# Graph-attention kernel on one core: the 4 MB matrix W is loaded behind weight tiles 24 to 27, and VectorE's eight products of it stand behind its last transpose

## The chip, the core and the metric

The kernel runs on one core of a Trainium2 chip. The metric is the device time of one execution in microseconds. Lower is better.

## The reference

96 nodes with 1024 features pass through two graph layers, each followed by a residual and a layer norm. The first is masked attention with 16 heads and seven dense 1024 x 1024 matrices. The second is a graph attention with one matrix W and a vector a of 2048 numbers. All is in fp32.

```python
q, k, v = x @ wq.T + bq, x @ wk.T + bk, x @ wv.T + bv
q2, k2, v2 = heads(q @ wiq.T + biq), heads(k @ wik.T + bik), heads(v @ wiv.T + biv)
scores = einsum('hnd,hmd->hnm', q2, k2) / 8 + mask        # mask from the edges' types
o = einsum('hnm,hmd->hnd', softmax(scores), v2)
x = layernorm(x + o @ wo.T + bo)
h = x @ W                                                  # second layer
al, ar = h @ a[:1024], h @ a[1024:]
e = exp(-leaky_relu(al[src] + ar[dst], 0.1))
h2 = segment_sum(e * h[dst], src) / (segment_sum(e, src) + 1e-5)
out = layernorm(x + elu(h2))
```

## The kernel before, in words

Everything is written out by hand, one program for each engine, with semaphores between them; nothing is reordered by a scheduler, so each engine and each DMA queue works strictly in the order of the code.

**The weight stream.** The seven matrices are cut into 28 tiles of 256 rows (1 MB each): tiles 0 to 3 are wq, 4 to 7 wk, 8 to 11 wiq, 12 to 15 wik, 16 to 19 wv, 20 to 23 wiv, 24 to 27 wo. A tile is loaded into one of six `raw` slots, half of it by SyncE's queue and half by ScalarE's (`load_bands`, L249). VectorE transposes it into one of six `wt` slots with two instructions (`transpose_tile`, L542), and TensorE multiplies from there. The load of tile n waits for the transposes of tile n - 6 (L253), and those wait for TensorE's use of tile n - 12 (L548). A tile of wo comes as four DMAs of 128 KB on each queue, all others as two of 256 KB.

**The loads of W.** `load` (L279) issues a tile, and then, where the tile stands in `GAT_W_AFTER` (L57), a quarter of W (256 of its columns, all rows) into `gat_w_sb`: two DMAs of 256 KB on each queue. So a number in that table says behind which tile's load a quarter stands in both queues. ScalarE's DMAs stand between its other work: it issues tile n + 6 behind the evacuation of tile n (L472 to L474), tile 26 between its first two groups of exponentials, and tile 27 behind the second (L488 to L491).

**What reads W.** Ahead of the second layer's matmuls the kernel forms W a for both halves of a. GpSimd makes eight products of W with the right half, each followed by a step of a running sum of W's rows (`wa_prod`, `wsum`, L375 to L389), and it waits for all four quarters first. ScalarE adds each product up (`add_up`, L443); from the third product on, GpSimd waits for the sum of two products before. VectorE makes eight products with the left half and sums each in the same instruction (`products_with_a`, L632).

**ScalarE between the layers (L492 to L502).** In this order: it copies the transposed probabilities of banks 0 and 2 out of PSUM, evacuates the first half of v2, takes the exponentials of banks 1 and 3, runs `add_up` 0 to 2, copies the transposed probabilities of banks 1 and 3 (L498), runs `add_up` 3, evacuates the second half of v2 (L500), and runs `add_up` 4 to 7.

**TensorE between the layers (L958 to L981, L1017 to L1036).** It waits for L498 before the first part of the output projection (`project(0, 0, ...)`, L942), and for L500 before it mixes heads 8 to 15 (L919). Then it runs the rest of the projection through tiles 24 to 27, with the transposition of the mixed heads (L927) in it. `graph_products` (L987) opens the second layer: it waits for all of W, for VectorE's eight products, for six of ScalarE's sums and for four of the residual chunks yT, which VectorE writes in `residual_1` (L664).

**VectorE's order before** is the loop over tiles (L675) with small steps behind named tiles, then L723 to L735: `divide_mix` (L648) scales the mixed heads, `evacuate_oT` (L654) brings their transposition to SBUF.

Of the kernel before, what the change touches and what calls it, by code (L numbers as in the profile page):

```python
# [30 lines left out]
def build(nc, x, src, dst, edge_type_5, etw, wq, bq, wk, bk, wv, bv, wiq, biq, wik, bik, wiv, biv, wo, bo,  # L31
# [10 lines left out]
    EC = 32  # L42
    EP = src.shape[0] // EC
    EG = 4
# [9 lines left out]
    T_WQ, T_WK, T_WIQ, T_WIK, T_WV, T_WIV, T_WO = [TPM * m for m in range(7)]  # L54
    BANDED_OUT = (T_WQ, T_WK, T_WV, T_WO)

    GAT_W_AFTER = (15, 17, 19, 21)  # L57

    BANK_ORDER = (0, 2, 1, 3)

# [10 lines left out]
    with ctx:  # L71
# [6 lines left out]
        def sem(name):  # L78
            return ctx.enter_context(nc.semaphore(name))
# [58 lines left out]
        def as_hot(t):  # L138
# [34 lines left out]
        gat_w_in = [sem(f"gat_w_in{g}") for g in range(4)]  # L173
        gat_a_in, out_done = sem("gat_a_in"), sem("out_done")
# [10 lines left out]
        keys_psum, keys_compared, src_hot_ready, dst_hot_ready, val_ready = (  # L185
            sem("keys_psum"), sem("keys_compared"), sem("src_hot_ready"), sem("dst_hot_ready"), sem("val_ready"))
# [28 lines left out]
        def col(c, w=1, p=N):  # L215
            return small[0:p, c:c + w]
# [32 lines left out]
        def load_bands(queue, tile, bands):  # L249

            m, slot, rows = matrix_of(tile), tile % NRAW, tile_rows(tile)
            if tile >= NRAW:
                queue.wait_ge(wt_ready, 2 * (tile - NRAW + 1))  # L253
            for a in bands:
                to = raw[32 * a:32 * a + 32, slot, :].rearrange("p (c i) -> p c i", c=8)
                if m == T_WO:
                    for g in range(2):
                        i0 = 512 * g + 128 * a
                        queue.dma_start(to[:, :, 128 * g:128 * g + 128], rows[:, :, i0:i0 + 128]  # L259
                                        ).then_inc(raw_in[slot], 16)  # L260
                else:
                    queue.dma_start(to, rows[:, :, 256 * a:256 * a + 256]).then_inc(raw_in[slot], 16)
# [9 lines left out]
        def load_gat_w(queue, g, bands):  # L272

            gw = gat_w.rearrange("(a k b) n -> a b k n", a=4, k=KC)
            cols = slice(TR * g, TR * g + TR)
            for a in bands:
                queue.dma_start(w_cols[32 * a:32 * a + 32, :, cols], gw[a, :, :, cols]).then_inc(gat_w_in[g], 16)

        def load(queue, tile, bands):  # L279

            load_bands(queue, tile, bands)
            if tile in GAT_W_AFTER:
                load_gat_w(queue, GAT_W_AFTER.index(tile), bands)

# [247 lines left out]
        def _(dve):  # L532
            links = [0]

            def link(ins):
                links[0] += 1
                ins.then_inc(dve_chain, 1)
                dve.wait_ge(dve_chain, links[0])
# [3 lines left out]
            def transpose_tile(tile):  # L542
                m, slot, to = matrix_of(tile), tile % NRAW, tile % NWT
                arrived[slot] += 0 if tile < HALVED_LOADS else 128 if m == T_WO else 64
                if arrived[slot]:
                    dve.wait_ge(raw_in[slot], arrived[slot])
                if tile >= NWT:
                    dve.wait_ge(tile_done, tile - NWT + 1)  # L548
                for j in range(2):
                    if tile < HALVED_LOADS:  # L550
                        dve.wait_ge(first_in[tile][j], 64)
                    if m in BANDED_OUT:
                        i = raw[:, slot, :].rearrange("p (A j i) -> p j A i", j=2, i=256)[:, j]
                        o = wt[:, to, :].rearrange("p (k j A b) -> p j A k b", k=KC, j=2, b=32)[:, j]
                    else:
                        i = raw[:, slot, :].rearrange("p (j c i) -> p j c i", j=2, i=256)[:, j]
                        o = wt[:, to, :].rearrange("p (k j c b) -> p j c k b", k=KC, j=2, b=32)[:, j]
                    nc.vector.transpose(o, i).then_inc(wt_ready, 1)  # L558
# [15 lines left out]
            def read_latest(g):  # L574
                dve.wait_ge(latest_psum, g + 1)
                nc.vector.tensor_reduce(latest_g[:, g, :], misc[g % 4][0:N, 0:EG * N].rearrange(
                    "p (c n) -> p n c", c=EG), AX.X, ALU.max).then_inc(latest_read, 1)
# [54 lines left out]
            def products_with_a(ks):  # L632

                for k in ks:
                    if k:
                        dve.wait_ge(wa_ready, k)
                    nc.vector.scalar_tensor_tensor(  # L637
                        out=junk[:, :], in0=w_cols[:, k, :], scalar=1.0, in1=gat_a_all[:, 0, :],
                        op0=ALU.mult, op1=ALU.mult, accum_out=wa[:, k, 0:1]).then_inc(wa_ready, 1)

            def divide_mix(g):

                dve.wait_ge(mix_psum, g + 1)
                to = mixed[:, g * HALF:(g + 1) * HALF].rearrange("p (e f a d) -> p e a f d", e=2, f=2, a=4)
                heads = acc[g][0:N, :].rearrange("p (a e f d) -> p e a f d", a=4, e=2, f=2)
                inv = col(ROWINV + 8 * g, 8).rearrange("p (a e f d) -> p e a f d", a=4, e=2, f=1)
                for e in range(2):
                    nc.vector.tensor_tensor(to[:, e], heads[:, e], inv[:, e].to_broadcast([N, 4, 2, 32]),  # L648
                                            ALU.mult).then_inc(mixed_ready, 1)
# [19 lines left out]
            def invert_rowsums(g):  # L669

                for b in (g, g + 2):
                    dve.wait_ge(probs_ready, 4 * BANK_ORDER.index(b) + 4)
                link(nc.vector.reciprocal(col(ROWINV + 8 * g, 8), col(ROWSUM + 8 * g, 8)))

            for tile in range(1, TILES):  # L675
                transpose_tile(tile)
                if tile == 2:
                    dve.wait_ge(etw_in, 16)
                    nc.vector.scalar_tensor_tensor(out=etw_a[:, :], in0=etw_all[:, :], scalar=-1.0,
                                                   in1=etw_all[:, :], op0=ALU.mult, op1=ALU.min  # L680
                                                   ).then_inc(etw_pre, 1)
                    dve.wait_ge(xT_ready, 2)
                if tile == 6:
                    dve.wait_ge(edge_cols_ready, 1)
                    dve.wait_ge(pool_const, 1)
                if 6 <= tile < 10:
                    compare_keys(2 * (tile - 6))
                    compare_keys(2 * (tile - 6) + 1)
                if 14 <= tile < 18:
                    read_latest(2 * (tile - 14))  # L690
                    read_latest(2 * (tile - 14) + 1)
                if tile == 17:
                    dve.wait_ge(count_psum, 1)
                    nc.vector.tensor_copy(countT[:, :], wide[0][0:N, 0:N]).then_inc(count_ready, 1)
                    dve.wait_ge(count_ready, 1)
                    nc.vector.tensor_scalar(absentT[:, :], countT[:, :], 0.5, NEG, ALU.is_lt, ALU.mult)
                    build_mask()
                    dve.wait_ge(mask_ready, 1)
                if tile == 19:
                    mask_scores(0)  # L700
                    mask_scores(2)
                if tile == 20:
                    mask_scores(1)
                    mask_scores(3)
                if tile == 22:
                    dve.wait_ge(keys_compared, EC // EG)
                    dve.wait_ge(gat_a_in, 16)
                    for g in range(4):
                        dve.wait_ge(gat_w_in[g], 64)
                    products_with_a((0,))  # L710
                if tile == 23:
                    products_with_a((1,))
                if tile == 24:
                    invert_rowsums(0)
                    divide_mix(0)
                    products_with_a((2,))
                if tile == 25:
                    evacuate_oT(0)
                    products_with_a((3,))
                if tile == 26:  # L720
                    products_with_a((4,))
                    invert_rowsums(1)
            divide_mix(1)  # L723
            products_with_a((5,))
            evacuate_oT(1)
            products_with_a((6, 7))
            residual_1(0)
            residual_1(1)
            dve.wait_ge(wa_ready, KC)
# [349 lines left out]
```

## Time and profile before

| | us |
|---|---|
| median of 3 runs | 163.2 |
| lowest and highest | 162.09 and 163.24 |
| the profiled execution, device time | 162.09 |
| its span, first to last instruction | 160.4 |
| TensorE busy in it | 144.9 |
| VectorE busy | 115.0 |
| ScalarE busy | 51.1 |
| GpSimd busy | 61.8 |

The times stand on the device's clock; the profile is one of those executions, and its span leaves out 1.7 us before the first and behind the last instruction. Times in the rows are us from the start of the span. Engines: PE is TensorE's matmul, PEld its weight load, DVE is VectorE, ACT ScalarE, POOL GpSimd, SP SyncE; a q behind a name is that engine's sequencer, which issues its DMAs. PE counts as busy while a matmul is in flight, so its share overstates it. An fp32 matmul appears as two records, so "x16" is eight matmuls.

### The profile page before, as it was taken

The numbers are of one execution on the slowest core, as the hardware profiler recorded it, in microseconds if no ns is written. First come the engines' busy times: TensorE is split into PE (matmuls) and PEld (weight loads), VectorE is DVE, ScalarE is ACT, GpSimd is POOL, SyncE is SP. The second block draws the span as 40 slices with busy tenths as digits, with TensorE's granted clock in tenths as the row PEclk, the third lists the DMA queues.
The fourth block names the chain that finished last, engine by engine and source line by source line (L and its number), as shares of the span: only waits on it lengthen the run. The fifth ranks groups of instructions, "written<-read, shape, count | busy, mean of one in ns | idle before, by whom it ended". The sixth has DMA issues, their size and how long they took to land.

```text
span 160.4 us, 3076 instructions
## 1 busy us (share of the span) xinstructions
PE 144.9 (90%) x1171; PEld 134.7 (84%) x1171; DVE 115.0 (72%) x238; ACT 51.1 (32%) x155; POOL 61.8 (39%) x57
## 2 busy tenths in 40 slices
PE   6999899999999999999999984897769999999940
PEld 6899899999999999999999853585769999887730
DVE  0464885999999556698899989839974372684362
ACT  3201112776824511211021104597241402043230
POOL 7971003999220490000000191008999993100000
PEclk9999999999999999999999999999655999999997
DMA  5999999999999999999999999992000000000003
GB/s 133 279 314 337 347 351 347 347 351 348 349 282 333 348 344 347 345 348 345 346 347 345 343 304 289 277 283 62 0 2 0 4 0 0 0 4 0 0 0 98
DMA packets 40223, 35.68 MB, mean 223 GB/s; under 512 B 2808, under 2 KB 39888, under 8 KB 40080
## 3 DMA queue, kind: packets, MB, share of 16 engines
q1 hardware_dynamic: 19936, 17.37, 37.2%
q10 hardware_dynamic: 19712, 16.98, 35.6%
q0 software_dynamic: 560, 1.13, 2.1%
q8 instruction: 9, 0.15, 0.4%
q14 instruction: 6, 0.05, 0.1%
HBM read 35.08 MB, written 0.39 MB: 221 GB/s over the span
## 4 chain that ended last, share of the span: by engine, by line
PE 48%; DMA 14%; issue 13%; DVE 7%; ACT 6%; ACTq 5%; POOL 4%; POOLq 0%; DVEq 0%
PE acc L835 32%; PE misc L942 9%; DMA raw<-in_L_gnn_wiv 8%; DMA raw<-in_L_gnn_wq 6%; ACT probs L439 3%; ACTq L259 2%; ACTq L269 2%; POOL wa_prod L380 2%; DVE wt L558 2%; PE acc L919 2%; POOL wsum L385 2%; ACT wa_prod L446 1%; PE misc L861 1%; PE acc L987 1%; PE wide L895 1%
## 5 line engine op out<-in xcount | busy, mean ns | idle before, releaser
L558 DVE STREAM_TRANSPOSE wt<-raw 128x1024 f32<-128x1024 f32 x56 | 66.0, 1219 | 13.1 <-DMA raw<-in_L_gnn_wq 5.7
L835 PE MATMUL acc<-xT,wt 128*128 128x96 f32 x384 | 45.1, 277 | 0.7 <-ACT qT L430 0.7
L835 PEld LDWEIGHTS acc<-xT,wt 128*128 128x128 f32 x384 | 43.6, 192 | 1.4 <-ACT qT L430 0.8
L380 POOL TENSOR_TENSOR wa_prod<-gat_w_sb,gat_a_all 128x1024 f32<-128x1024 f32 x8 | 19.7, 2462 | 44.4 <-DMA gat_w_sb<-in_L_gnn_W 31.7
L942 PE MATMUL misc<-qT,wt 128*128 128x96 f32 x128 | 17.8, 308 | 1.8 <-issue 1.8
L942 PEld LDWEIGHTS misc<-qT,wt 128*128 128x128 f32 x128 | 17.4, 223 | 2.2 <-issue 2.2
L849 PE MATMUL wide<-wt,vT 128*96 128x256 f32 x64 | 14.7, 381 | 0.5 <-DVE wt L558 0.5
L835 PE MATMUL acc<-kT,wt 128*128 128x96 f32 x128 | 15.1, 276 | 0.0
L835 PEld LDWEIGHTS acc<-kT,wt 128*128 128x128 f32 x128 | 14.6, 192 | 0.0
L835 PE MATMUL acc<-qT,wt 128*128 128x96 f32 x128 | 14.5, 276 | 0.0
L835 PEld LDWEIGHTS acc<-qT,wt 128*128 128x128 f32 x128 | 14.4, 192 | 0.1
L446 ACT ACTIVATE wa_prod<-wa_prod 128x1024 f32<-128x1024 f32 x8 | 8.4, 1056 | 15.8 <-POOL wa_prod L380 15.8
L849 PEld LDWEIGHTS wide<-wt,vT 128*96 128x96 f32 x64 | 10.1, 164 | 3.8 <-DVE wt L558 0.9
L452 ACT ACTIVATE latest_g<-node_ids,edge_cols 99x96 f32<-99x96 f32 x32 | 9.4, 363 | 5.8 <-issue 5.8
L637 DVE SCALAR_TENSOR_TENSOR scratch<-gat_w_sb,gat_a_all 128x1024 f32<-128x1024 f32 x8 | 11.0, 1374 | 0.0
L393 POOL TENSOR_TENSOR small<-small 96x1 f32<-96x1 f32 x2 | 1.1, 566 | 21.9 <-DVE small L623 21.9
L385 POOL TENSOR_TENSOR wsum<-wsum,gat_w_sb 128x384 f32<-128x384 f32 x6 | 9.1, 1523 | 0.0
L369 POOL TENSOR_TENSOR v_mixed<-probsT,edge_work 99x3072 bf16<-99x3072 bf16 x1 | 5.3, 5319 | 7.6 <-ACT probsT L455 7.6
L361 POOL TENSOR_SCALAR probs<-probs 99x3072 bf16<-99x3072 bf16 x1 | 8.0, 7965 | 0.1
L568 DVE SCALAR_TENSOR_TENSOR scratch<-misc,edge_cols,later 99x99 f32<-99x99 f32 x32 | 7.9, 307 | 0.0
L439 ACT ACTIVATE probs<-probs,small 96x96 f32<-96x96 f32 x16 | 5.8, 367 | 6.4 <-issue 6.4
L430 ACT ACTIVATE vT<-acc,biasT 128x96 f32<-128x96 f32 x8 | 2.3, 337 | 15.6 <-issue 12.6
(152 smaller groups left out, 167.0 us busy)
## 6 DMA issues: line engine op xcount, KB each, us to landing
raw<-in_L_gnn_wk SPq DMA_DIRECT2D x8, 256.0 KB, 12.6
raw<-in_L_gnn_wk ACTq DMA_DIRECT2D x8, 256.0 KB, 13.3
raw<-in_L_gnn_wiq SPq DMA_DIRECT2D x8, 256.0 KB, 11.2
raw<-in_L_gnn_wiq ACTq DMA_DIRECT2D x8, 256.0 KB, 11.4
raw<-in_L_gnn_wik SPq DMA_DIRECT2D x8, 256.0 KB, 11.8
raw<-in_L_gnn_wik ACTq DMA_DIRECT2D x8, 256.0 KB, 9.8
gat_w_sb<-in_L_gnn_W SPq DMA_DIRECT2D x8, 256.0 KB, 11.6
raw<-in_L_gnn_wv SPq DMA_DIRECT2D x8, 256.0 KB, 11.5
```

The source lines that it names most:

```text
L361: nc.gpsimd.tensor_scalar(src_hot, src_hot, 0.0, None, ALU.is_equal).then_inc(src_hot_ready, 1)
L380: nc.gpsimd.tensor_tensor(wa_prod[:, k % 2, :], w_cols[:, k, :], gat_a_all[:, 1, :], ALU.mult).then_inc(wa_prod_ready, 1)
L385: ins = nc.gpsimd.tensor_tensor(wsum[:, :], first, w_cols[:, k, 0:3 * P], ALU.add)
L439: nc.scalar.activation(probs[:, hh, :], probs[:, hh, :], ACT.Exp, bias=col(NMAX + 4 * b + slot_of(hh)), accum_out=col(ROWSUM + hh)).then_i ...
L446: nc.scalar.activation(wa_prod[:, k % 2, :], wa_prod[:, k % 2, :], ACT.Copy, accum_out=wa[:, k, 1:2]).then_inc(wa1_ready, 1)
L452: last = nc.scalar.activation(apart[:, j, :], node_ids[:, :], ACT.Square, scale=-1.0, bias=edge_cols[:, 1, EG * g + j:EG * g + j + 1])
L558: nc.vector.transpose(o, i).then_inc(wt_ready, 1)
L568: last = nc.vector.scalar_tensor_tensor(out=junk[0:EP, at + j * EP:at + (j + 1) * EP], in0=misc[g % 4][0:EP, j * EP:(j + 1) * EP], scalar= ...
L637: nc.vector.scalar_tensor_tensor(out=junk[:, :], in0=w_cols[:, k, :], scalar=1.0, in1=gat_a_all[:, 0, :], op0=ALU.mult, op1=ALU.mult, accu ...
L835: last = nc.tensor.matmul(acc[turn % 2][:, j * N:(j + 1) * N], wt[:, slot, k * TR + j * P:k * TR + (j + 1) * P], rhs[:, k, :], start=(k == ...
L849: last = nc.tensor.matmul(wide[t // 2][0:N, (t % 2) * TR:(t % 2 + 1) * TR], vT[:, k, :], wt[:, slot, k * TR:(k + 1) * TR], start=(i == 0), ...
L942: last = nc.tensor.matmul(misc[2 + t // 2][:, i * N:(i + 1) * N], wt[:, tile % NWT, at:at + P], oT[:, k, :], start=(i == 0 and k == 0), st ...
```

## The change

The table of W's loads names tiles 24 to 27 in place of 15, 17, 19 and 21. VectorE's eight products leave the loop over tiles: one now stands behind its last transpose, ahead of `divide_mix(1)`, two behind that, and five behind `evacuate_oT(1)`. The wait for W moves with them. No instruction is added or taken away.

```diff
-    GAT_W_AFTER = (15, 17, 19, 21)
+    GAT_W_AFTER = (T_WO, T_WO + 1, T_WO + 2, T_WO + 3)
...
-                if tile == 22:
-                    dve.wait_ge(keys_compared, EC // EG)
-                    dve.wait_ge(gat_a_in, 16)
-                    for g in range(4):
-                        dve.wait_ge(gat_w_in[g], 64)
-                    products_with_a((0,))
-                if tile == 23:
-                    products_with_a((1,))
                 if tile == 24:
                     invert_rowsums(0)
                     divide_mix(0)
-                    products_with_a((2,))
                 if tile == 25:
                     evacuate_oT(0)
-                    products_with_a((3,))
                 if tile == 26:
-                    products_with_a((4,))
                     invert_rowsums(1)
+            dve.wait_ge(keys_compared, EC // EG)
+            dve.wait_ge(gat_a_in, 16)
+            for g in range(4):
+                dve.wait_ge(gat_w_in[g], 64)
+            products_with_a((0,))
             divide_mix(1)
-            products_with_a((5,))
+            products_with_a((1, 2))
             evacuate_oT(1)
-            products_with_a((6, 7))
+            products_with_a((3, 4, 5, 6, 7))
             residual_1(0)
```

SyncE's DMA queue from the last tiles of wik on (L277 is W, L262 the tiles of wv and wiv, L259 those of wo), before (-) and with the change (+):

```order
 L262 DMA raw<-in_L_gnn_wik 32x8x256 x8
+L262 DMA raw<-in_L_gnn_wv 32x8x256 x8
+L262 DMA raw<-in_L_gnn_wiv 32x8x256 x8
+L259 DMA raw<-in_L_gnn_wo 32x8x128 x4
 L277 DMA gat_w_sb<-in_L_gnn_W 32x8x256 x2
-L262 DMA raw<-in_L_gnn_wv 32x8x256 x4
+L259 DMA raw<-in_L_gnn_wo 32x8x128 x4
 L277 DMA gat_w_sb<-in_L_gnn_W 32x8x256 x2
-L262 DMA raw<-in_L_gnn_wv 32x8x256 x4
+L259 DMA raw<-in_L_gnn_wo 32x8x128 x4
```

The quarters of W stood among the tiles of wv and wiv and now stand one behind each tile of wo, so the last quarter ends the queue.

VectorE from the transposes of tiles 21 and 22 to the residual, before (L558 transposes, two a tile; L637 is a product of W; L648 and L654 scale and evacuate the mixed heads):

```order
L558 STREAM_TRANSPOSE wt<-raw 128x4x8x32 x4
L637 SCALAR_TENSOR_TENSOR scratch,gat_w_sb<-gat_w_sb,gat_a_all 128x1024
L558 STREAM_TRANSPOSE wt<-raw 128x4x8x32 x2
L637 SCALAR_TENSOR_TENSOR scratch,gat_w_sb<-gat_w_sb,gat_a_all 128x1024
L558 STREAM_TRANSPOSE wt<-raw 128x4x8x32 x2
```

And with the change, the same engine from the transpose of tile 27 on:

```order
L558 STREAM_TRANSPOSE wt<-raw 128x4x8x32 x2
L637 SCALAR_TENSOR_TENSOR scratch,gat_w_sb<-gat_w_sb,gat_a_all 128x1024
L648 TENSOR_TENSOR v_mixed<-acc,small 96x4x2x32 x2
L637 SCALAR_TENSOR_TENSOR scratch,gat_w_sb<-gat_w_sb,gat_a_all 128x1024 x2
L654 TENSOR_TENSOR qT<-misc,biasT 128x384
L637 SCALAR_TENSOR_TENSOR scratch,gat_w_sb<-gat_w_sb,gat_a_all 128x1024 x5
L664 SCALAR_TENSOR_TENSOR vT<-misc,biasT,xT 128x96 x8
```

Before, the first five products stood between transposes and two stood directly ahead of the residual (L664); now five do.

## Rows read from the trace of the kernel before

**Rows 1.** The page's 40 slices of the span: DMA share in tenths, and GB/s

```profile
DMA  5999999999999999999999999992000000000003
GB/s 133 279 314 337 347 351 347 347 351 348 349 282 333 348 344 347 345 348 345 346 347 345 343 304 289 277 283 62 0 2 0 4 0 0 0 4 0 0 0 98
```

**Rows 2.** Timeline of POOL (GpSimd): start, duration, line, and idle time ahead

```profile
91.50 4.31 POOL L380 TENSOR_TENSOR wa_prod<-gat_w_sb,gat_a_all 128x1024 f32<-128x1024 f32 x2 [31.70 <-DMA gat_w_sb<-in_L_gnn_W]
...
117.76 2.00 POOL L380 TENSOR_TENSOR wa_prod<-gat_w_sb,gat_a_all 128x1024 f32<-128x1024 f32 x1
119.72 0.86 POOL L385 TENSOR_TENSOR wsum<-wsum,gat_w_sb 128x384 f32<-128x384 f32 x1
120.66 3.76 POOL L380 TENSOR_TENSOR wa_prod<-gat_w_sb,gat_a_all 128x1024 f32<-128x1024 f32 x1
...
127.42 1.88 POOL L385 TENSOR_TENSOR wsum<-wsum,gat_w_sb 128x384 f32<-128x384 f32 x1
129.39 3.21 POOL L380 TENSOR_TENSOR wa_prod<-gat_w_sb,gat_a_all 128x1024 f32<-128x1024 f32 x1
```

**Rows 3.** Timeline of ACT (ScalarE) and its DMA issues, 86 to 118 us

```profile
86.53 0.34 ACT L430 ACTIVATE vT<-acc,biasT 128x96 f32<-128x96 f32 x1 [3.05 <-PE acc L835]
...
101.71 1.79 ACTq L259 DMA_DIRECT2D raw<-in_L_gnn_wo  x2
...
107.64 1.05 ACT L446 ACTIVATE wa_prod<-wa_prod 128x1024 f32<-128x1024 f32 x1
...
112.01 0.84 ACT L463 ACTIVATE probsT<-misc 96x384 f32<-96x384 f32 x2
...
116.84 0.58 ACT L469 ACTIVATE v_mixed<-wide 96x512 f32<-96x512 f32 x1
```

**Rows 4.** Timeline of PE (TensorE), 112 to 143 us

```profile
112.96 3.14 PE L942 MATMUL misc<-qT,wt 128*128 128x96 f32 x16 [1.76 <-issue]
117.47 2.82 PE L919 MATMUL acc<-v_mixed,probsT 96*96 96x64 f32 x16 [1.37 <-ACT v_mixed L469]
...
126.69 8.20 PE L942 MATMUL misc<-qT,wt 128*128 128x96 f32 x72
134.73 1.89 PE L987 MATMUL acc<-gat_w_sb,vT 128*96 128x256 f32 x8
```

**Rows 5.** Timeline of DVE (VectorE)

```profile
79.86 4.62 DVE L558 STREAM_TRANSPOSE wt<-raw 128x1024 f32<-128x1024 f32 x4
...
114.80 2.03 DVE L637 SCALAR_TENSOR_TENSOR scratch<-gat_w_sb,gat_a_all 128x1024 f32<-128x1024 f32 x1
...
116.99 2.37 DVE L558 STREAM_TRANSPOSE wt<-raw 128x1024 f32<-128x1024 f32 x2
...
127.37 1.21 DVE L637 SCALAR_TENSOR_TENSOR scratch<-gat_w_sb,gat_a_all 128x1024 f32<-128x1024 f32 x1
...
128.63 1.76 DVE L637 SCALAR_TENSOR_TENSOR scratch<-gat_w_sb,gat_a_all 128x1024 f32<-128x1024 f32 x1
...
134.94 0.99 DVE L664 SCALAR_TENSOR_TENSOR vT<-misc,biasT,xT 128x96 f32<-128x96 f32 x4 [2.58 <-PE misc L942]
```

**Rows 6.** DMA issues: KB of each, median us from issue to landing

```profile
gat_w_sb<-in_L_gnn_W SPq DMA_DIRECT2D x8, 256.0 KB, 11.6
...
raw<-in_L_gnn_wo SPq DMA_DIRECT2D x16, 128.0 KB, 8.1
```

**Rows 7.** Windows: stretch, then PE, PEld, DVE, ACT, POOL busy, PEclk, DMA share, GB/s

```profile
96.00:100.00 4.00, 2.04 (x12) 1.40 (x10) 4.00 (x5) 1.54 (x8) 0.64 (x1) 1.00 1.21 289
113.00:114.00 1.00, 1.00 (x8) 1.00 (x8) 1.00 (x2) 0.00 (x0) 0.92 (x2) 0.79 0.00 0
117.00:123.00 6.00, 5.54 (x30) 5.54 (x31) 4.25 (x6) 1.56 (x3) 5.84 (x4) 0.50 0.00 1
123.00:124.00 1.00, 1.00 (x7) 1.00 (x7) 0.00 (x0) 0.00 (x0) 1.00 (x1) 0.59 0.00 0
154.00:157.00 3.00, 0.00 (x0) 0.00 (x0) 1.95 (x7) 0.62 (x2) 0.56 (x1) 1.00 0.00 0
```

## The prediction, made before the changed kernel ran

> **What bounds the kernel now.** I read the page first. Its slices show the DMA engines full from the second to the 27th slice, at 345 GB/s or so, and then at 280 to 290 [rows 1]: W's 4 MB lie inside the weight stream, and the stream ends near 109.5 us. It looks as if moving 4 MB out of a saturated stream would bring every later tile forward by 12 us. The timelines say otherwise. TensorE has no gap worth naming up to tile 20. VectorE's transposes of tiles 18 and 19 start at 79.86 [rows 5], because it builds the mask between tiles 17 and 18 from matmuls that TensorE does with tile 15. Arrivals do not set that moment. Since the load of tile 24 waits for the transposes of tile 18, it cannot be issued before 79.86 + half of 4.62 = 82.2 us, with or without W in the stream.
>
> The second thing is what waits for W. GpSimd starts its products at 91.50 [rows 2], and ScalarE takes the sums of them in the middle of its work for the attention. Two waits of TensorE come from this: 1.76 us ahead of 112.96, until ScalarE has copied probsT (112.01, lasting 0.84), which stands behind the third sum, and 1.37 us ahead of 117.47, until it has evacuated v2 (116.84), which stands behind the fourth [rows 3, 4]. Behind them the granted clock is at 0.50, the 1.2 GHz level, from 114 to 123 us, and comes back in the 124th us [rows 7]. From 134.73 on the second layer runs, each step on the last one [rows 4].
>
> **The change, part by part.**
>
> *When W is complete.* All that is to be moved from 82.2 us on is wo and W. wo is 16 DMAs of 128 KB on each queue, 4.2 MB; W is 8 of 256 KB on each, 4.2 MB [rows 6]. In slices 25 to 27, with wo in them, the rate was 277 to 289 GB/s, and about 345 with the other tiles and W [rows 1, 7]: 14.8 us for wo and 12.2 us for W. W is then complete at 82.2 + 27.0 = 109.2; I take 111, since the flow needs a start and ScalarE's queue joins only behind its evacuation at 86.53 [rows 3]. The ends: all 8.4 MB at 345 GB/s from 82.2 on give 106.5; and if a queue alone moved only half of the rate, ScalarE's half, begun at 87, would give 115. What becomes free is the DMA time between 70 and 82 us. Nothing can use it, as the slots are full. So W, complete by 91.5 before, is some 19.5 us later.
>
> *The loads on ScalarE.* Its issues of tiles 24 to 27 now have 8 DMAs of W among them. They meet a queue that has drained, instead of a full one, so the exponentials should start no later than before and the last issue should still end near 103.5 (before: 101.71 + 1.79) [rows 3]. If it ends up to 5 us later, the wait for W hides that. I cost it at nothing.
>
> *VectorE's products leave the loop.* The first two (2.5 us) no longer stand ahead of tiles 23 and 24, but TensorE is held there by ScalarE's exponentials, not by transposes. The tiles behind `divide_mix(0)` move up: 25, 26 and 27 end at 115.3 in place of 119.36 (116.99 + 2.37), by the three products that stood among them and took about 1.1, 1.1 and 2.0 of it [rows 5]. Worth nothing by itself, as TensorE now stands.
>
> *The first wait.* GpSimd: two products in 4.3 us from 111 on, to 115.3 [rows 2]. VectorE's product 0 starts at 115.3, and GpSimd's sum step then waits for its 1.2 us. (The rows for that stand below.) Sum step 0.86 and third product 2.0 [rows 2]: done at 119.5. ScalarE's third sum takes 1.25 and the copy of probsT 0.84 [rows 3]: TensorE begins the projection at 121.7 in place of 112.96, 8.7 us later. The fourth product ends at 122.5, its sum and v2 at 124.4, when TensorE is still in the projection's first eight matmuls. So the second wait is swallowed.
>
> *TensorE from there.* Before, from 112.96 to 134.9 it took 21.9 us: 1.4 of wait, and much of the rest at the lower clock. 8 matmuls of L942 took 3.14 where the rate of the later ones (8.20 for 36) gives 1.8; the mixing with 2.82 and 3.3 us of L942 up to 123.6 were at half rate [rows 4, 7]. That is 1.3 + 1.4 + 1.7 = 4.4 us lost to the clock, and 16.2 of work. After: TensorE resumes after a gap of 10 us (it has nothing between 111.2 and 121.7), so I take it to be at 1.2 GHz. If it gets 2.4 GHz back after as much continuous work as before (117.47 to 123.6, 6.1 us), it loses 3.0. It ends the projection at 121.7 + 16.2 + 3.0 = 140.9, 6.0 later than before.
>
> *VectorE's tail.* Here products and GpSimd's work meet. The rows: a product of VectorE takes 1.21 us at 127.37 and 2.03 at 114.80 and 1.76 at 128.63 while GpSimd works; a product of GpSimd takes 2.00 at 117.76 with no product of VectorE beside it, and 3.76 and 3.21 when one is; a sum step goes from 0.86 to 1.88 [rows 2, 5]. Each excess is what the other's instruction had left: at 128.63 VectorE waited until GpSimd's 127.42 + 1.88 = 129.30, then took its 1.2. So they take turns, whole instructions at a time. Now products 1 to 5 of VectorE fall into the end of GpSimd's chain. By turns, with mixing over at 128.3: dividing (0.8) 129.1; product 1 behind a sum step 130.5; product 2 behind a GpSimd product 133.7; the evacuation of oT 134.3 (its matmuls end at 133.1); product 3 behind a sum step 135.8; product 4 behind GpSimd's last product 139.0; product 5 behind its last step 141.1; 6 and 7 alone 143.6. The first residual of 1.0 us ends at 144.6, where the second layer's matmuls can start: 134.73 before, so 9.9 later. The other condition, the second residual, ends at 145.6, when before it ended at 135.93: 9.7 later. The end moves by 9.8.
>
> The Trainium skill (SBUF — State Buffer, "Who interferes with whom") says that GpSimd and a VectorE instruction with two SBUF inputs exclude each other for the whole instruction; the trace's turns agree. By it the sum is the 9.8 above; without it the 6.1 of the second case below.
>
> **Sum.** 162.1 (the profiled execution, its span of 160.4 and 1.7 around it) + 9.8 = 171.9. It was the fastest of three runs, with a median of 163.2, so on the medians' footing 173.0. I say 172.5.
>
> **The bounds of the sum.** The same walk with W complete at 106.5 gives + 5.7, with 115 it gives + 13.8, since nearly every microsecond of W's arrival goes through.
>
> **Rivals.**
>
> *The two engines do not hold each other back.* Then the tail costs 1.25 a product: evacuation of oT 133.6, five products to 139.9, and TensorE's end at 140.9 decides. + 6.1, 168.2 to 169.3. For it: VectorE's 1.21 at 127.37, with GpSimd's 127.42 beside it [rows 2, 5]. Against it: GpSimd's rows got longer just then.
>
> *The clock falls a second time, or W is later still.* VectorE ends 3.4 us behind TensorE's last projection matmul. TensorE idle from 154 on kept 1.00 for at least 3 us [rows 7], but 1.8 us ahead of 112.96, after a thin stretch (busy 2.04 of 4.00 in 96 to 100), was followed by 0.79. If it falls, up to 6 us at half clock cost 3 more: 175 to 176. W complete at 115 gives as much, 176. The skill (TensorE: Matmul & The Clock Gate, "What's actually happening") has activity release a throttle that is on by default, so such a gap would count against the next matmuls.
>
> *W comes in time after all, not slower.* If the freed DMA time is used and W is complete by 100 us, GpSimd's first two products still lie ahead of ScalarE's first sum (107.64), nothing in the chain is late, and the third step is no longer lengthened by VectorE's product. The second wait of 1.37 goes, five products ahead of the residual give back about 0.6: 161 to 162.5. It decides at W complete by about 101. Against it: the fourth quarter stands behind tile 27, which waits for the transposes of tile 21, and 8.4 MB from 82.2 to 101 would be 446 GB/s where no slice has over 351 [rows 1].
>
> **How the numbers follow.** The forecast 0.53; no holding back 0.17; clock or later arrival 0.24; in time 0.06, a third of it faster. About 1% is what a measurement of this kernel can tell from no change. The first three are all slower by more: 0.94. The range takes the forecast, the first rival with a slightly earlier W, and most of the second: 167 to 178.
>
> **What would show it.** Right: tile 24's first DMA of wo issued at 82 to 84 us, DMA near idle ahead of that; GpSimd's first product at 110 to 112; probsT (L463, second time) near 121; TensorE's gap of 9 to 11 us ahead of L942; VectorE's five products ahead of the residual at over 1.8 us each on average, and graph_products near 144.5. Wrong, step by step: W complete before 105 or behind 114; ScalarE held in its DMA issues beyond 108; products at 1.25 us each and graph_products directly behind the projection; the clock at 1.00 through 122 to 127, which would take 3 us off, or at 0.50 behind 145, which would add as much.

## The result and the profile after

The changed kernel takes 183.84 us in the median of 12 runs (182.57 to 185.21), beside 162.67 of the kernel before in the same rounds (159.70 to 164.08, 12 runs). The ratio is 1.139 with a 95% interval of 1.132 to 1.146; it is taken against the quicker runs of the kernel before, whose runs fall on two levels near 160 and 163 us, and the medians alone give 1.130. The prediction was 172.5 us, range 167 to 178: it had the direction right, and less than half of the loss, 9.3 us of 21.2 by the medians. The profiled execution has a span of 182.9 us, 22.5 more than before.

The page's slices, where [rows 1] stand for before. First the DMA share in tenths, then GB/s:

```profile
DMA  6999999999999999999999999900000000000002
GB/s 143 276 322 344 347 346 347 348 346 327 300 349 333 348 333 310 297 262 212 201 227 297 291 301 300 189 14 0 0 2 4 0 0 0 0 4 0 0 0 86
```

The rate leaves its 345 well ahead of wo, and slices 19 to 21 are at 201 to 227, though the engines' share stays at 9. The windows give the stretches (columns as in [rows 7]; the last three are PEclk, DMA share, GB/s):

```profile
76.00:80.00 4.00, 4.00 (x38) 4.00 (x38) 3.57 (x14) 0.57 (x2) 0.00 (x0) 1.00 1.11 288
82.00:86.00 4.00, 4.00 (x46) 3.91 (x45) 3.96 (x8) 0.00 (x0) 0.00 (x0) 1.00 1.12 207
90.00:94.00 4.00, 3.97 (x21) 2.80 (x20) 3.93 (x10) 0.57 (x2) 0.00 (x0) 1.00 1.19 217
98.00:102.00 4.00, 1.30 (x5) 0.50 (x4) 3.16 (x3) 1.54 (x8) 0.00 (x0) 0.91 1.15 298
114.00:118.00 4.00, 4.00 (x36) 3.54 (x35) 2.65 (x4) 2.41 (x14) 0.00 (x0) 1.00 1.06 206
153.00:159.00 6.00, 3.81 (x10) 2.60 (x11) 2.81 (x11) 0.00 (x0) 0.00 (x0) 0.50 0.00 0
```

SyncE's and ScalarE's DMA issues (start, duration, line):

```profile
82.71 3.14 SPq L259 DMA_DIRECT2D raw<-in_L_gnn_wo  x4
...
103.39 2.31 SPq L277 DMA_DIRECT2D gat_w_sb<-in_L_gnn_W  x2
```

```profile
81.14 0.32 ACTq L262 DMA_DIRECT2D raw<-in_L_gnn_wiv  x1
...
105.67 0.38 ACT L439 ACTIVATE probs<-probs,small 96x96 f32<-96x96 f32 x1 [5.68 <-issue]
...
109.99 2.17 ACTq L277 DMA_DIRECT2D gat_w_sb<-in_L_gnn_W  x2
```

Tile 24 is issued at 82.71, as foretold. But DMA was not idle ahead of it: ScalarE's half of the last tile of wiv is issued only at 81.14, behind an evacuation. ScalarE's last quarter of W is issued at 109.99 to 112.2, 6.6 us behind SyncE's.

GpSimd, then TensorE, where [rows 2] and [rows 4] stand for before:

```profile
121.50 4.31 POOL L380 TENSOR_TENSOR wa_prod<-gat_w_sb,gat_a_all 128x1024 f32<-128x1024 f32 x2 [63.91 <-DMA gat_w_sb<-in_L_gnn_W]
```

```profile
106.19 1.47 PE L948 MATMUL misc<-ident,probs 96*96 96x96 f32 x4 [5.86 <-ACT probs L439]
107.45 5.62 PE L843 MATMUL wide<-wt,vT 128*96 128x256 f32 x16
...
131.72 3.70 PE L936 MATMUL misc<-qT,wt 128*128 128x96 f32 x16 [12.00 <-issue]
...
141.46 8.47 PE L936 MATMUL misc<-qT,wt 128*128 128x96 f32 x72
155.19 3.70 PE L981 MATMUL acc<-gat_w_sb,vT 128*96 128x256 f32 x8 [5.26 <-DVE vT L664]
```

VectorE's products, [rows 5] before:

```profile
123.51 3.38 DVE L637 SCALAR_TENSOR_TENSOR scratch<-gat_w_sb,gat_a_all 128x1024 f32<-128x1024 f32 x1
...
142.41 1.53 DVE L637 SCALAR_TENSOR_TENSOR scratch<-gat_w_sb,gat_a_all 128x1024 f32<-128x1024 f32 x1
...
143.99 2.90 DVE L637 SCALAR_TENSOR_TENSOR scratch<-gat_w_sb,gat_a_all 128x1024 f32<-128x1024 f32 x1
...
152.02 1.89 DVE L637 SCALAR_TENSOR_TENSOR scratch<-gat_w_sb,gat_a_all 128x1024 f32<-128x1024 f32 x1
...
153.84 1.88 DVE L664 SCALAR_TENSOR_TENSOR vT<-misc,biasT,xT 128x96 f32<-128x96 f32 x8
```

So W is complete at 121.5, not at 111. Everything behind has the shape of the prediction: TensorE waits 12.0 us until ScalarE has got through three sums, five products of VectorE take 11.4 us ahead of the residual, and the second layer starts at 155.19, where it started at 134.73: 20.5 us later. Its first eight records take 3.70 in place of 1.89, at a clock of 0.50; that and the next few make the other 2.0 of the 22.5.

### The profile page after: what moved, and what is told of

The parts are those of the page before. It is cut to its first block, busy times and chain, and to the rows that moved or that the text cites. A ratio compares the mean times of both kernels' runs of the same rounds, so it can differ in the third digit from the quotient of the medians.

```text
span 182.9 us, 3076 instructions
## 1 busy us (share of the span) xinstructions
PE 147.3 (81%) x1171; PEld 134.1 (73%) x1171; DVE 123.1 (67%) x238; ACT 51.3 (28%) x155; POOL 63.3 (35%) x57
## 4 chain that ended last, share of the span: by engine, by line
PE 40%; DVE 23%; issue 19%; ACTq 7%; DMA 6%; ACT 2%; POOLq 0%; POOL 0%; DVEq 0%
PE acc L829 28%; DVE scratch L637 8%; DVE wt L558 8%; DMA raw<-in_L_gnn_wq 6%; ACTq L277 3%; ACTq L259 2%; PE misc L936 2%; PE acc L981 2%; ACTq L269 2%; PE wide L843 2%; PE acc L913 2%; DVE probs L607 1%; ACT probs L439 1%; PE misc L855 1%; PE wide L889 1%
## 5 line engine op out<-in xcount | busy, mean ns | idle before, releaser
L558 DVE STREAM_TRANSPOSE wt<-raw 128x1024 f32<-128x1024 f32 x56 | 65.7, 1216 | 12.3 <-DMA raw<-in_L_gnn_wq 6.1
L380 POOL TENSOR_TENSOR wa_prod<-gat_w_sb,gat_a_all 128x1024 f32<-128x1024 f32 x8 | 20.8, 2602 | 64.4 <-DMA gat_w_sb<-in_L_gnn_W 63.9
L936 PE MATMUL misc<-qT,wt 128*128 128x96 f32 x128 | 16.8, 295 | 12.0 <-issue 12.0
L936 PEld LDWEIGHTS misc<-qT,wt 128*128 128x128 f32 x128 | 16.2, 209 | 12.6 <-issue 12.4
L637 DVE SCALAR_TENSOR_TENSOR scratch<-gat_w_sb,gat_a_all 128x1024 f32<-128x1024 f32 x8 | 19.2, 2396 | 0.2
L843 PE MATMUL wide<-wt,vT 128*96 128x256 f32 x64 | 16.7, 418 | 0.5 <-DVE wt L558 0.5
L843 PEld LDWEIGHTS wide<-wt,vT 128*96 128x96 f32 x64 | 11.3, 184 | 4.6 <-DVE wt L558 0.9
L648 DVE TENSOR_TENSOR v_mixed<-acc,small 96x256 f32<-96x256 f32 x4 | 1.5, 415 | 17.8 <-PE acc L913 17.8
L981 PE MATMUL acc<-gat_w_sb,vT 128*96 128x256 f32 (+1 forms) x32 | 7.6, 394 | 5.3 <-DVE vT L664 5.3
L981 PEld LDWEIGHTS acc<-gat_w_sb,vT 128*96 128x96 f32 x32 | 5.2, 191 | 6.7 <-issue 5.4
L948 PE MATMUL misc<-ident,probs 96*96 96x96 f32 x16 | 3.4, 294 | 6.9 <-ACT probs L439 6.7
## 6 DMA issues: line engine op xcount, KB each, us to landing
raw<-in_L_gnn_wiq SPq DMA_DIRECT2D x8, 256.0 KB, 11.2
raw<-in_L_gnn_wik ACTq DMA_DIRECT2D x8, 256.0 KB, 10.2
raw<-in_L_gnn_wv SPq DMA_DIRECT2D x8, 256.0 KB, 11.2
```

The lines of the kernel that those rows point to most:

```text
L380: nc.gpsimd.tensor_tensor(wa_prod[:, k % 2, :], w_cols[:, k, :], gat_a_all[:, 1, :], ALU.mult).then_inc(wa_prod_ready, 1)
L637: nc.vector.scalar_tensor_tensor(out=junk[:, :], in0=w_cols[:, k, :], scalar=1.0, in1=gat_a_all[:, 0, :], op0=ALU.mult, op1=ALU.mult, accu ...
L843: last = nc.tensor.matmul(wide[t // 2][0:N, (t % 2) * TR:(t % 2 + 1) * TR], vT[:, k, :], wt[:, slot, k * TR:(k + 1) * TR], start=(i == 0), ...
L936: last = nc.tensor.matmul(misc[2 + t // 2][:, i * N:(i + 1) * N], wt[:, tile % NWT, at:at + P], oT[:, k, :], start=(i == 0 and k == 0), st ...
L981: last = nc.tensor.matmul(acc[part][0:N, 0:cols.stop - cols.start], yT[:, k, :], gat_w_sb[:, k, cols], start=(k == 0), stop=(k == KC - 1))
```

## The experiments

The theory at this point: W's arrival sets the time through GpSimd, ScalarE's order and VectorE's turns with GpSimd, and it came late because one DMA queue at a time was working between 82 and 90 us. All ratios below are to the kernel before in the same rounds; where there is none, the time is a median alone. Spans and starts are from one profiled execution of each kernel. The six kernels that load W behind tiles 24 to 27 on both queues (the changed one and experiments 2, 3, 4, 6 and 8) had W complete between 119.45 and 121.50, so a difference of 1 or 2 us in the arrival shows nothing.

**1 and 2. The two halves of the change, alone.** The kernel with the products moved and the loads as before:

```diff
-    GAT_W_AFTER = (T_WO, T_WO + 1, T_WO + 2, T_WO + 3)
+    GAT_W_AFTER = (15, 17, 19, 21)
```

> The change's VectorE part alone: W is loaded behind tiles 15, 17, 19 and 21 as before, and the eight products stand where the change puts them. If the loss comes from W's late arrival (my theory), this stays near the kernel before: GpSimd's chain runs undisturbed up to about 121 us, TensorE's two waits of 1.8 and 1.4 us shrink by up to 1.5 together, and the five products ahead of the residual end 0 to 2 us behind TensorE: 161 to 165 us. If the place of the products by itself is what costs (rival: VectorE as the bound of the tail), it is 168 us or more.

166.82 us, ratio 1.039 (1.032 to 1.047): neither range. With W there at 91 us, the last five products still run from 123.79 to 135.22, 11.4 us as in the whole change, since GpSimd's chain lasts to that time anyway. The place of the products costs 4.0 us by the medians, and 6.3 by the ratio, without any late arrival. Of the 4.6 us between the two profiled spans (165.0 and 160.4), 1.8 is the later start of the second layer, at 136.56; the rest comes behind it, where its first records take 3.70 in place of 1.89, at a clock of 0.50. I had priced the place only where W is late.

The kernel before with the loads alone moved:

```diff
-    GAT_W_AFTER = (15, 17, 19, 21)
+    GAT_W_AFTER = (T_WO, T_WO + 1, T_WO + 2, T_WO + 3)
```

> The change's loads alone: W behind tiles 24 to 27, the products in the loop over tiles as before. VectorE then waits for W ahead of the transposes of tile 23, so all weight tiles from 23 on wait with it. Theory (W complete at about 121 us sets everything): tile 23 is transposed near 125 us in place of 100, TensorE takes it up 19 us later than before, and the kernel takes 181 to 187 us, as much as the whole change or a little more. If it is below 175 us, the arrival of W is not what costs.

180.95 us, ratio 1.126 (1.116 to 1.137), just under the range. VectorE sat 24.7 us in front of product 0 until 121.01. By the medians the loads cost 18 us, the products 4 and the whole change 21; by the ratios it is 20, 6 and 22. Either way most of it is the loads, and the two parts overlap.

**3. Which addresses a quarter reads.**

```diff
-            cols = slice(TR * g, TR * g + TR)
             for a in bands:
+                cols = slice(TR * ((g + a) % 4), TR * ((g + a) % 4) + TR)
```

> The whole change, but the DMA of band a takes the columns of quarter (g + a) mod 4 in place of quarter g: the same sizes, packets, order and queues, only other addresses at a time. Between 82 and 96 us the changed kernel moved 195 to 233 GB/s where I had 285 to 345. Theory A (addresses: all DMAs of a quarter read the same 1 KB of every 4 KB row): the rate between 88 and 96 us rises to 280 or more, W is complete at 112 to 115 us, and the time falls to 174 to 178 us. Theory B (the queues: one of them short of DMAs, the two out of step): nothing changes, W complete at 121 us and 182 to 186 us.

183.89 us, ratio 1.148 (1.137 to 1.158). The windows 82:86, 86:90 and 90:94 are at 209, 204 and 212 GB/s, as before the edit (207, 208, 217). Which columns W's DMAs read is not it; the reads of wo were not varied.

**4. ScalarE's order in the changed kernel.**

```diff
-            for k in range(3):
-                add_up(k)
             evacuate_probsT((1, 3))
-            add_up(3)
             evacuate_v2(1)
-            for k in range(4, KC):
+            for k in range(KC):
                 add_up(k)
```

> The whole change, but ScalarE copies the transposed probabilities of banks 1 and 3 and evacuates the second half of v2 ahead of all its eight sums of GpSimd's products. Theory (W reaches TensorE's gap of 12 us through ScalarE's order): the gap goes to under 1 us, VectorE's product 0 now holds back the scaling of heads 8 to 15 until about 127 us, and the second layer's first matmul comes 7 to 10 us earlier, near 146: 174 to 178 us. Rival (VectorE's and GpSimd's turns at the tail set the end whatever TensorE does): under 3 us of gain, 181 us or more.

178.42 us, ratio 1.112 (1.099 to 1.124), just above the range: 5.4 us of gain. TensorE's gap of 12 us is gone and the second layer starts at 146.60:

```profile
119.85 1.92 PE L933 MATMUL misc<-qT,wt 128*128 128x96 f32 x16
...
131.83 9.02 PE L933 MATMUL misc<-qT,wt 128*128 128x96 f32 x64 [3.00 <-DVE qT L651]
146.60 3.65 PE L978 MATMUL acc<-gat_w_sb,vT 128*96 128x256 f32 x8 [5.76 <-ACT wa_prod L446]
...
153.08 0.33 PE L1021 MATMUL misc<-wa_sum,ones 128*96 128x2 f32 x2 [1.95 <-DVE wa_sum L722]
```

8.6 us are won there, and part is given back, since now ScalarE's last sums, behind GpSimd's chain, are late. So W reaches TensorE by two ways, and this takes away only the first.

**5. W behind tiles 20 to 23.**

```diff
+    GAT_W_AFTER = (20, 21, 22, 23)
```

> The whole change, but W's quarters stand behind tiles 20 to 23 in place of 24 to 27. Those loads wait for no late slot: SyncE's queue sat 8.8 us waiting for tile 24's slot, and ScalarE issues tiles 20 to 23 at 70 to 82 us. Theory (only the moment at which W is complete counts, and only if it is later than about 101 us): W complete near 95 us, everything as in the run with the products alone, 165 to 168 us. Rival (W next to the last tiles is harmful by itself, through the queues): 172 us or more.

169.60 us, between the two. GpSimd starts at 100.19, not 95. ScalarE's issues of W and wo now meet full queues, so its second group of exponentials comes at 103.33 (100.05 before). TensorE waits for it, tile 22 then takes 6.10 us in place of 3.62, and mixing of heads 0 to 7 comes at 111.05 (105.23 before); with it all that is behind.

**6. GpSimd's products cut to 8 columns** (the rest of that half of W a is left out).

```diff
-nc.gpsimd.tensor_tensor(wa_prod[:, k % 2, :], w_cols[:, k, :], gat_a_all[:, 1, :], ALU.mult
+nc.gpsimd.tensor_tensor(wa_prod[:, k % 2, 0:8], w_cols[:, k, 0:8], gat_a_all[:, 1, 0:8], ALU.mult
...
-nc.scalar.activation(wa_prod[:, k % 2, :], wa_prod[:, k % 2, :], ACT.Copy,
+nc.scalar.activation(wa_prod[:, k % 2, 0:8], wa_prod[:, k % 2, 0:8], ACT.Copy,
```

> The whole change, but GpSimd forms and ScalarE sums only 8 of the 1024 columns of each of its eight products; the rest of that part of W a is left out. The sum of W's rows stays whole. W still arrives at 121 us. Theory (GpSimd's whole instructions stand both ahead of TensorE's restart and between VectorE's products): TensorE restarts at 125 to 127 us in place of 131.7, VectorE's last five products take 1.2 to 1.6 us each in place of 2.3, graph_products starts near 146 in place of 155.2: 173 to 177 us. Rival (the arrival alone sets it, the two engines hardly hold each other): 179 us or more.

171.13 us, 12.7 under the changed kernel and 1.9 under the range. W was complete at 119.45 in its profile, 2 us earlier, which the edit does not explain, and TensorE restarted at 122.10. VectorE's products, alone:

```profile
135.63 1.22 DVE L637 SCALAR_TENSOR_TENSOR scratch<-gat_w_sb,gat_a_all 128x1024 f32<-128x1024 f32 x1
...
140.69 1.23 DVE L637 SCALAR_TENSOR_TENSOR scratch<-gat_w_sb,gat_a_all 128x1024 f32<-128x1024 f32 x1
```

The last five take 1.22 or 1.23 us each, where 1.5 to 3.2 stood; nothing was changed on VectorE. And the second layer starts 23.7 us behind W's arrival, where 33.7 stood, with first records of 1.94 us: TensorE had no 5 us gap ahead of them.

```profile
143.19 1.94 PE L981 MATMUL acc<-gat_w_sb,vT 128*96 128x256 f32 x8
```

**7. All of W on SyncE's queue.**

```diff
-            if tile in GAT_W_AFTER:
-                load_gat_w(queue, GAT_W_AFTER.index(tile), bands)
+            if tile in GAT_W_AFTER and bands == EVEN_BANDS:
+                load_gat_w(queue, GAT_W_AFTER.index(tile), (0, 1, 2, 3))
```

> The whole change, but all four bands of each quarter of W go through SyncE's queue, none through ScalarE's. Theory (one queue alone moves 190 to 210 GB/s, two together 300): once ScalarE's queue is done, near 106 us, the rate falls to about 200 and W is complete at 121 to 125 us in spite of equal bytes; ScalarE is no longer held in its issues, so its second group of exponentials starts near 100 in place of 105.7 and the clock stays at 1.00 there, which W's wait hides: 182 to 187 us. Rival (the rate was low between 82 and 96 us because of what was read, not of the number of queues): 300 GB/s also behind 106 us, W complete by 119, 178 to 182 us.

188.73 us; W complete at 125.86, just past the range. The DMA queues of this kernel in the window 114 to 118 us (packets, MB, share of 16 engines):

```profile
q1 hardware_dynamic: 1153, 0.81, 104.6%
q10 hardware_dynamic: 40, 0.02, 2.3%
```

and of the changed kernel in the window 88 to 90 us:

```profile
q1 hardware_dynamic: 550, 0.38, 113.8%
q10 hardware_dynamic: 25, 0.02, 4.8%
```

q1 is SyncE's queue, q10 ScalarE's. Alone, q1 moves 0.81 MB in 4 us and 0.38 in 2, 203 and 190 GB/s, with its packets filling the engines' time by the profile. A full share is thus no sign of full speed. One rival is left. SyncE's queue carries bands 0 and 1 of each tile (L65), which are partitions 0 to 63, and ScalarE's bands 2 and 3, partitions 64 to 127; each DMA writes a single band of 32. In this experiment SyncE's queue carried all four bands of W, but each DMA still wrote one, so a queue alone mostly wrote to a part of the partitions at a time. Whether the 200 GB/s belong to the queue or to the partitions, no run tells. ScalarE's second group of exponentials came at 99.11 in place of 105.67 and TensorE's clock stayed at 1.00 there, which the wait for W swallowed: it became 23.9 us.

**8. The queues in step.**

```diff
+                if 22 <= tile < 26:
+                    sp.wait_ge(acc_read, tile - 5)
                 load(sp, tile, EVEN_BANDS)
```

> The whole change, but SyncE issues tiles 22 to 25 only when ScalarE may issue them too (behind the evacuation of tiles 16 to 19), so its tile 24 starts at 86.5 us in place of 82.7 and both queues run in step. Theory (one queue alone moves 190 to 210 GB/s, two with equal work 300): there is less to see between 82 and 86 us, then 280 to 345 GB/s from about 90 us on where the changed kernel had 195 to 233, and W is complete at 118 to 122 us although the loads start 4 us later: 181 to 185 us. Rival (these bytes move slowly whatever the queues do, so that a late start is lost): W complete at 124 us or later, 187 us or more.

182.18 us, ratio 1.121 (1.113 to 1.128), W complete at 120.04 though wo starts at 87.15: in the range, and no later with a start 4.4 us later. But the rate was 222, 248 and 272 GB/s in 86:90, 90:94 and 94:98, and 293 only from 98 on, less than the theory said. So a queue working alone is part of the low rate, not all of it: even with both, it took about 11 us from the start of wo to reach 290.

**9. W behind tiles 22 to 25: the prediction's own arrival.**

```diff
+    GAT_W_AFTER = (22, 23, 24, 25)
```

> The whole change, but W's quarters stand behind tiles 22 to 25. W should then be complete between those of the last two placements (100 us behind tiles 20 to 23, 121.5 behind 24 to 27), near the 111 us that the prediction took. Theory (the prediction's walk from W's arrival to the end holds, only the arrival was mis-sized): whatever the arrival is, the first matmul of the second layer starts 33 to 34 us behind GpSimd's first product, and with an arrival of 109 to 112 us the time is 171 to 175 us. Rival (the walk was wrong too): over 177 or under 169 us.

172.49 us, ratio 1.078 (1.068 to 1.088). Its rows:

```profile
109.67 4.32 POOL L380 TENSOR_TENSOR wa_prod<-gat_w_sb,gat_a_all 128x1024 f32<-128x1024 f32 x2 [52.54 <-DMA gat_w_sb<-in_L_gnn_W]
```

```profile
142.95 3.70 PE L981 MATMUL acc<-gat_w_sb,vT 128*96 128x256 f32 x8 [5.02 <-DVE vT L664]
```

33.3 us lie between them. The prediction had 111 and 144.6, 33.6 us, and 172.5 for the whole. The sum holds better than its steps: the mixed heads' evacuation comes at 129.92, 20.3 us behind the arrival where the prediction had 23.3, and the five products then take 11.2 us where it had 9.3. The loss to the kernel before is 10.6 us by the medians, foretold 9.3 to 9.8. In one table, all kernels with the products in their new place and ScalarE's old order:

| W behind tiles | GpSimd's first product | second layer's first matmul | between | median |
|---|---|---|---|---|
| 15, 17, 19, 21 | 91.27 | 136.56 | 45.3 | 166.82 |
| 20 to 23 | 100.19 | 140.13 | 39.9 | 169.60 |
| 22 to 25 | 109.67 | 142.95 | 33.3 | 172.49 |
| 24 to 27, in step | 120.04 | 154.06 | 34.0 | 182.18 |
| 24 to 27 | 121.50 | 155.19 | 33.7 | 183.84 |
| 24 to 27, SyncE's queue | 125.86 | 159.85 | 34.0 | 188.73 |

From an arrival of 110 us on, each microsecond goes through whole; ahead of it, about a third does.

**10 and 11. What this says about the kernel before.** First ScalarE's order alone (it ran after the other one, whose 157.7 us its expectation names):

```diff
-            for k in range(3):
+            for k in range(2):
                 add_up(k)
             evacuate_probsT((1, 3))
-            add_up(3)
             evacuate_v2(1)
-            for k in range(4, KC):
+            for k in range(2, KC):
                 add_up(k)
```

> The kernel before with ScalarE's order alone changed: two sums ahead of the copy of probsT and the evacuation of v2, six behind. It parts the gain of the 157.7 us version into its two steps. If TensorE's two waits and the half clock were most of it, this gives 158 to 160.5 us; if the place of VectorE's products was (they and GpSimd's instructions take turns, so GpSimd's chain ends late and the sum over both halves of a waits for it), 160.5 to 162.5 us.

160.02 us, in the first range, but the ratio is 1.000 (0.995 to 1.004): no gain that can be told. In its profile TensorE's waits for ScalarE ahead of the projection and the mixing are gone, but tile 22 takes 6.23 us in place of 3.62, and TensorE waits for VectorE instead, 1.15 us here and 1.10 further on, where products stand ahead of an evacuation and of a transpose:

```profile
115.15 2.02 PE L941 MATMUL misc<-qT,wt 128*128 128x96 f32 x16 [1.15 <-DVE qT L653]
```

Then, with it, VectorE's products 2 to 5 earlier:

```diff
                     invert_rowsums(0)
+                    products_with_a((2, 3))
                     divide_mix(0)
-                    products_with_a((2,))
...
-                    products_with_a((3,))
+                    products_with_a((4,))
...
-                    products_with_a((4,))
+                    products_with_a((5,))
...
             divide_mix(1)
-            products_with_a((5,))
+            products_with_a((6,))
             evacuate_oT(1)
-            products_with_a((6, 7))
+            products_with_a((7,))
```

> The kernel before, with two steps that the theory suggests. ScalarE sums two of GpSimd's products ahead of the copy of probsT and the evacuation of v2, and six behind, so neither waits for GpSimd's third and fourth product. VectorE's products 2 and 3 stand ahead of the scaling of heads 0 to 7, where it sat idle for 3.2 us and GpSimd too, 4 and 5 behind tiles 25 and 26, one each behind the scaling and the evacuation of heads 8 to 15. Theory: TensorE's waits of 1.8 and 1.4 us go and with them the half clock of 10 us, GpSimd's chain ends 1 to 2 us earlier, and the sum over both halves of a at 134 us or earlier replaces TensorE as the bound: 157 to 160.5 us. Rival (the sum of the eighth product bounds it already): 161 to 163 us, no change.

157.73 us (157.06 to 158.63), in the range.

> The version of the kernel before with two sums of ScalarE first and VectorE's products 2 to 5 earlier, once more in five rounds, for an interval: its four runs gave 157.1 to 158.6 us beside 160.0 to 164.2 of the kernel before. It is faster than the fast runs of the kernel before by 1 to 3%.

157.87 us, ratio 0.971 (0.966 to 0.976), beside 161.15 to 164.96 of the kernel before in these rounds. All ten runs of this version, 157.1 to 158.7, are below the lowest of the kernel before in any of the rounds, 159.48, so the gain is 1% at the least. They are also below all ten of experiment 10 (158.88 to 161.48), so it needs the place of the products; the products without ScalarE's new order were not run. In its second profile the granted clock is at full in all slices but the last (the first one had one slice at 0.5), and TensorE goes from tile 23 into the projection without a wait:

```profile
PEclk9999999999999999999999999999999999999995
```

```profile
109.38 1.89 PE L848 MATMUL wide<-wt,vT 128*96 128x256 f32 x8
111.11 1.92 PE L941 MATMUL misc<-qT,wt 128*128 128x96 f32 x16
...
132.45 0.33 PE L1029 MATMUL misc<-wa_sum,ones 128*96 128x2 f32 x2 [1.31 <-DVE wa_sum L730]
```

The last row shows what is late next: the sums behind GpSimd's chain.

## Why the prediction was wrong

**The step that failed is "When W is complete".** It put W at 111, with ends of 106.5 and 115; it was 121.5, beyond both. The step took all bytes from 82.2 us on as wo and W, and let them flow at the full rate of two queues from there to the end. Four things are in the 10.5 us, read from the 4 us windows between 82 and 122 us, which add up to 9.35 MB:

- I counted 8.4 MB from 82.2 on. There were some 0.95 MB more, 0.84 of them on ScalarE's queue, whose halves of the last tiles of wiv were not through, as ScalarE issues them behind evacuations. At 298 GB/s 0.95 MB are 3.2 us. "DMA near idle ahead of that" was wrong for the same reason.
- Between 82 and 94 us the rate was 207 to 217, and 259 to 98 us. At 298 the same bytes need 4.0 us less.
- From 98 to 114 the mixture of wo and W ran at 295 to 300, where I had 285 for one and 345 for the other, 311 together: 1.2 us.
- The end ran out slowly, behind 116 us on ScalarE's queue alone: 1.0 MB from 114 to 121.5, some 4 us longer than at 298.

That makes 12.4 us, of which the 1.8 that I had added to 109.2 covered a part: 10.6, where 10.5 is to be explained.

I had put half the rate for a queue alone into the upper end, but only for the length of ScalarE's half. The real end was a queue alone at both ends of the stretch, each time at some 200 or less, and bytes left over ahead of it. The place of the miss is thus shown; why a queue alone moves only 200 is not (experiment 7).

**"The loads on ScalarE: I cost it at nothing."** The exponentials did not start earlier but 5.6 us later (105.67, before 100.05), TensorE idled 5.9 us for them, and tile 22 ran at half clock, 5.62 in place of 3.62. ScalarE's last issue ended at 112.2, 8.7 us later, where I had allowed for 5. The cover I named held all the same: experiment 7 took the late exponentials away and the wait for W ate it. With W earlier there is no such cover, as experiment 5 shows.

**The first wait** held in mechanism and length. Arrival to TensorE's restart: 10.7 us foretold, 10.2 measured. Experiment 4 shows that it goes through ScalarE's order.

**The clock ahead of the projection.** I let 1.2 GHz last 6.1 us behind the restart, a loss of 3.0. In this profile the granted clock was 0.58 over 132 to 136 us and 1.00 from there, a loss of about 1.8. In experiment 3, where only the columns that W's DMAs read are others, it stood at 0.50 until 140 us, 9 behind the restart at 131.09. So the term differs from one profile to another.

**VectorE's tail** held in mechanism: five products 9.3 us foretold, 11.4 measured. Experiment 6 shows its cause, GpSimd's work. The Trainium skill (SBUF — State Buffer, "Who interferes with whom") says that a VectorE instruction with two SBUF inputs contends with a GpSimd instruction that reads SBUF, for a pair of ports that is an exclusive lock. The traces agree: 1.2 us alone, up to 3.4 in company. But the price of the products' place is not tied to a late W, as experiment 1 shows.

**The sum behind the arrival** held better than its steps: 33.6 us foretold, 33.7 measured. The evacuation of oT came at 141.94, 20.4 us behind the arrival in place of 23.3, and the five products took 2.1 us more than foretold. In experiment 3 it was the other way: the clock came back late, the evacuation stood at 144.04, most of GpSimd's chain was over by then, and the five products took 9.0; from arrival to the second layer it was 33.9 us. So a miss in one step is made up by the next, and that the sum fits to 0.1 us is in part luck.

**The rivals.** "The two engines do not hold each other back" fell with experiments 1 and 6. "W comes in time" did not happen here, and its price of 161 to 162.5 us was wrong: experiment 1, with W there at 91, took 166.82. Its breakpoint of 101 us was too sharp, as experiment 5 with 100.19 still cost 3 us over experiment 1, by the queues on ScalarE. "The clock falls a second time, or W is later still" happened in both its parts. VectorE ended 5.3 us behind TensorE, not 3.4, and the clock stood at 0.50 from 153 to 159 us: 2 us. I gave it 0.24 and as its price the one or the other, 175 to 176.

**What stays open** is whether a queue alone is held to 200 GB/s by itself or by the partitions that it writes (experiment 7), why the two together need some 11 us to come back to 290 GB/s (experiment 8), and the rest of the trough at 90 to 94 us, when both had work. The columns that W's DMAs read are excluded by experiment 3; packet sizes and issue order were not tried.

## What to carry to other kernels

A load that shares a saturated stream is not free to move to its end: compute its completion from what each queue still holds, queue by queue, with the rate of a queue alone for the stretches where the other is empty, and let the arrival's error go through the sum before the range is set. Then look at what waits for it in the middle of an in-order engine: a sum that nobody needs yet can stand in front of a copy that TensorE needs. And place two-input VectorE work where GpSimd idles, rather than where VectorE idles.

## What the runs showed of the hardware

One queue alone, each DMA of which wrote 32 partitions, moved 190 to 203 GB/s with a DMA share of over 1; two with full work 345 with 256 KB DMAs and 280 to 300 with wo in them. A VectorE product of 128 x 1024 takes 1.2 us alone and 1.5 to 3.4 beside GpSimd's products. TensorE's clock was at 1.2 GHz behind idle stretches of 5.3, 5.9 and 12.0 us.
